# Attention scores as one plain float32 product instead of a product of high and low parts

## Chip, cores and metric

The kernel runs on one core of a Trainium2 chip. The metric is the device time of one execution in microseconds (us); of the kernel before three executions are known. The profile is one execution recorded by the hardware profiler. TensorE multiplies matrices, VectorE and ScalarE work on rows of elements (both read the results of TensorE), GpSimd does elementwise work on SBUF alone, and SyncE (SP) issues the loads and stores.

## The reference

x is 16 batches of 112 rows of 256, the context 16 batches of 375 rows of 256. The weights are 256 x 256.

```
q = layernorm(x) @ Wq.T + bq ;  k = ctx @ Wk.T + bk ;  v = ctx @ Wv.T + bv
x = x + softmax(q @ k.T) @ v
xn = layernorm(layernorm(x)) * gamma + beta
x = x + fake_quant_127(xn) @ ternary(weight).T     # one scale over the whole of xn
```

All is float32. The scale of the quantisation is the largest absolute value of the whole xn, so the last product can't start before every batch has been through the attention.

## The kernel before

Wq and Wk are multiplied into one matrix (L444), and the bias of q goes with it (L451), so that the scores are (layernorm(x) @ qk + qk_b) @ ctx.T: 112 x 256 by 256 x 375 for each batch, with the transposed context (ctx_t) as the right side. In the same way the values are taken last: probs @ ctx first (L426, written transposed as o_t), then o_t @ Wv (L399, "att").

Most products of TensorE are built from three fp32r products: a value is split into a high part, which is its fp32r rounding, and a low part, which is the rest, and high x high, high x low and low x high are summed in PSUM. The high part is a copy by ScalarE, the low part a subtraction by VectorE or GpSimd. This is done for xn_t and qk (L386), for o_t and Wv (L399) and for q and ctx_t (L366). The product of probs with ctx (L426), the product of the two weights (L444) and the transpositions are plain float32.

The work is a software pipeline written out by hand. Every engine runs a function tick(t, par); t is the batch whose ctx product is done in the tick, par the buffer of two. In tick t TensorE does, in this order: the transposition of probs(t) (L354), the scores of batch t+1 (L366), in even ticks q of batches t+2 and t+3 (L386), att of batch t-1 (L399), the transposition of xn(t+4) (L406), the transposition of z(t-3) (L417) and probs(t) @ ctx(t) (L426). In tick 0 the scores come ahead of the transposition. Ticks 4 to 11 are a hardware loop over pairs of ticks. The engines run only by semaphores; each takes its instructions in order, so an instruction that waits holds everything behind it.

The other engines' part of a tick, in order. ScalarE: o_t_hi(t-1) (L561), probs_t (L564), the affine step of batch t-4 (L553), in even ticks q_t_hi of two batches (L539), the exponentials of batch t+1 (L546), xn_t_hi (L532), and at the end the high copy of ctx_t of batch t+3 (L526), which waits for its load and for scores(t+1). VectorE: o_t_lo (L735), xn (L657), statistics of x (L666), the negative maximum of the scores (L687), z (L650), x + attention of batch t-1 (L761) with its statistics (L725, L729), in even ticks q_t_lo (two instructions, L641), the maximum of y (L784), xn_t_lo (L634). GpSimd: the reciprocal roots of both layernorms (L307 to L309, L320 to L322), x + bv (L313), and ctx_t_lo of batch t+3 (L296). The ctx_t_lo of batch 0 is made by VectorE (L807).

SP issues all loads in one order (L245 to L266): x in four parts (batches 0-1, 2-5, 6-9, 10-15), the weights wqk and wvf, bv, and for each batch ctx_t (128 partitions of 750, L239) and ctx (125 partitions of 768, L243). Each of these two has two buffers in SBUF. The load of ctx_t(b) waits until ctx_t_lo(b-2) has been made, the load of ctx(b) until the product of ctx(b-2) is done. In the loop the load of ctx(b) is followed by that of ctx_t(b+3).

After tick 15 come the affine step, the maximum over all batches, the rounding, the last product (L515) and the stores.

Of the kernel before, what the change touches and what calls it, by code (L numbers as in the profile page):

```python
# [7 lines left out]
BF16 = mybir.dt.bfloat16  # L8
# [15 lines left out]
def cross_attention_then_ternary_ffn(nc, x, ctx, ctx_t, wqk, wvf, bv, out):  # L24
# [12 lines left out]
    with ExitStack() as stack:  # L37
# [36 lines left out]
        SKE = SK + SK % 2  # L74
        ctx_t_hi, ctx_t_lo = sb("ctx_t_hi", [P, 2, KD, SKE], F32R), sb("ctx_t_lo", [P, 2, KD, SKE], F32R)
# [5 lines left out]
        q_t_hi, q_t_lo = sb("q_t_hi", [P, KD, 2, SQ], F32R), sb("q_t_lo", [P, KD, 2, SQ], F32R)  # L81
# [72 lines left out]
        q_t_in_psum, q_t_hi_ready, q_t_lo_ready = sem("q_t_in_psum"), sem("q_t_hi_ready"), sem("q_t_lo_ready")  # L154
        ctx_t_pad_ready, ctx_t_hi_ready, ctx_t_lo_ready = sem("ctx_t_pad_ready"), sem("ctx_t_hi_ready"), sem("ctx_t_lo_ready")
# [118 lines left out]
        def _(pool):  # L274
# [10 lines left out]
            if SKE > SK:  # L285
                for tile in (ctx_t_hi, ctx_t_lo):
                    for b in range(2):
                        nc.gpsimd.memset(tile[:, b, :, SK:SKE].bitcast(F32), 0.0).then_inc(ctx_t_pad_ready, 1)
            pool.wait_ge(half_ready, 3)

            def low_ctx_t(b, par):
                if have(b, 0, B - 1):
                    at_least(pool, ctx_t_hi_ready, b + 1)
                    if isinstance(b, int) and b == 1:
                        pool.wait_ge(ctx_t_lo_ready, 1)
                    nc.gpsimd.tensor_tensor(ctx_t_lo[:, par, :, 0:SK], ctx_t_sb[:, par, :].rearrange("p (k t) -> p k t", k=KD),  # L296
                                            ctx_t_hi[:, par, :, 0:SK].bitcast(F32), ALU.subtract).then_inc(ctx_t_lo_ready, 1)

            def tick(t, par):
                other = (par + 1) % 2  # L300
                if isinstance(t, int) and -2 <= t <= 0:
                    low_ctx_t(t + 3, other)
# [20 lines left out]
                if not (isinstance(t, int) and t <= 0):  # L323
                    low_ctx_t(t + 3, other)
# [23 lines left out]
        def _(pe):  # L348
# [108 lines left out]
            pe.wait_ge(ctx_t_pad_ready, 4)  # L457
# [63 lines left out]
        def _(act):  # L521
            def high_ctx_t(t, other):
                if have(t + 3, 0, B - 1):
                    at_least(act, ctx_t_in[other], landed(t + 3, other))
# [103 lines left out]
        def _(dve):  # L628
# [7 lines left out]

            def low_q_t(t, par):
                if par == 0 and have(t + 2, 0, B - 1):
                    for m in range(KD):
                        at_least(dve, q_t_hi_ready, q_chunks(t, m))  # L640
                        nc.vector.scalar_tensor_tensor(out=q_t_lo[:, m, :, :].rearrange("p b s -> p (b s)"),  # L641
                                                       in0=ps_q(t, m), scalar=qk_b[:, m:m + 1],
                                                       in1=q_t_hi[:, m, :, :].rearrange("p b s -> p (b s)").bitcast(F32),
                                                       op0=ALU.add, op1=ALU.subtract).then_inc(q_t_lo_ready, 1)
# [86 lines left out]
            def tick(t, par):  # L731
# [74 lines left out]
            dve.wait_ge(ctx_t_hi_ready, 1)  # L806
            nc.vector.tensor_tensor(ctx_t_lo[:, 0, :, 0:SK], ctx_t_sb[:, 0, :].rearrange("p (k t) -> p k t", k=KD),  # L807
                                    ctx_t_hi[:, 0, :, 0:SK].bitcast(F32), ALU.subtract).then_inc(ctx_t_lo_ready, 1)
            low_q_t(-2, 0)
# [77 lines left out]
```

## Time and profile before

| what | us |
|---|---|
| three executions | 115.97, 115.92, 115.39 (median 115.92) |
| span of the profiled execution, first to last instruction | 114.2 |
| TensorE busy, matmuls | 98.7 |
| VectorE busy | 89.5 |
| GpSimd busy | 67.9 |
| ScalarE busy | 62.2 |
| mean granted TensorE clock | 0.968 of full |

No time of the profiled execution itself is given beside its span; the median of the timed ones is 1.7 us above the span. Times in the rows below are microseconds from the start of the span. A busy matmul is not one at its peak, as matmuls are pipelined and overlap: the starts of two records tell more than the length of one. TensorE is PE, its weight load PEld, VectorE DVE, ScalarE ACT, GpSimd POOL, and SPq the issuing of a load. "x12" behind a row is the number of records merged into it, and the bracket at its end the idle time before it and what ended it.

### The profile page before, as it was taken

How to read it: one execution, taken by the hardware profiler on the slowest of the kernel's cores; microseconds unless marked ns; L12 is line 12 of the kernel's file. 1: busy time of each engine (PE TensorE's matmuls, PEld its weight loads, DVE VectorE, ACT ScalarE, POOL GpSimd, SP SyncE). 2: the span in 40 equal slices, each digit the busy share in tenths (PEclk: the TensorE clock that was granted, in tenths of full speed). 3: DMA queues.
4: the chain of work that ended last, by engine and by line, in shares of the span. 5: the costliest groups of instructions: out<-in, count | busy, mean ns of one | idle time of the engine just before them, and what ended most of it. 6: DMA issues, size and time to landing. Idle time of an engine off the chain costs nothing.

```text
span 114.2 us, 2489 instructions
## 1 busy us (share of the span) xinstructions
PE 98.7 (86%) x713; PEld 90.0 (79%) x713; DVE 89.5 (78%) x237; ACT 62.2 (54%) x160; POOL 67.9 (59%) x116
## 2 busy tenths in 40 slices
PE   6886879619999999998998998998999999999940
PEld 6766579418999899897997997987989998878520
DVE  0447983618989999999999999999788878669830
ACT  4034675443418185783965868483885575427320
POOL 3222840825698594788688877959869543207440
PEclk9999999985599999999999999999999999999999
DMA  4999699554425354434535354464522230000785
GB/s 104 273 315 297 159 224 269 155 177 157 143 105 159 107 195 148 153 89 186 170 136 171 138 172 135 137 200 143 164 111 85 85 120 0 0 6 0 229 251 162
DMA packets 8600, 17.23 MB, mean 151 GB/s; under 512 B 592, under 2 KB 4288, under 8 KB 8592
## 3 DMA queue, kind: packets, MB, share of 16 engines
q1 hardware_dynamic: 8592, 17.13, 49.4%
q8 instruction: 4, 0.07, 0.2%
q14 instruction: 4, 0.03, 0.1%
HBM read 15.29 MB, written 1.84 MB: 150 GB/s over the span
## 4 chain that ended last, share of the span: by engine, by line
DVE 27%; PE 27%; issue 15%; DMA 15%; POOL 6%; ACT 3%; DVEq 2%; POOLq 1%; SPq 1%; ACTq 0%
PE ps_o_t L426 9%; DMA ctx_t_sb<-ctx_t 8%; DMA x_sb<-x 7%; PE ps_scores L366 4%; DVE z L650 4%; PE ps_att L399 4%; DVE q_t_lo L641 3%; DVE x_sb L761 3%; DVE stats L725 3%; DVE xn L657 2%; DVE stats L666 2%; DVE neg_max L687 2%; PE ps_scores L433 2%; PE ps_probs_t L354 2%; POOL rstd L322 2%
## 5 line engine op out<-in xcount | busy, mean ns | idle before, releaser
L296 POOL TENSOR_TENSOR ctx_t_lo<-ctx_t_sb,ctx_t_hi 128x750 fp32r<-128x750 f32 x15 | 24.8, 1650 | 5.4 <-ACT ctx_t_hi L526 5.4
L426 PE MATMUL ps_o_t<-probs_t,ctx_sb 125*128 125x112 f32 x192 | 25.5, 285 | 0.3 <-issue 0.3
L426 PEld LDWEIGHTS ps_o_t<-probs_t,ctx_sb 125*128 125x128 f32 x192 | 23.9, 200 | 0.7 <-issue 0.7
L526 ACT CAST ctx_t_hi<-ctx_t_sb 128x750 fp32r<-128x750 f32 x16 | 13.2, 826 | 7.5 <-DMA ctx_t_sb<-ctx_t 7.5
L650 DVE TENSOR_SCALAR z<-x_sb,mv,rstd 112x256 f32<-112x256 f32 (+1 forms) x16 | 15.2, 949 | 1.1 <-issue 1.0
L546 ACT ACTIVATE probs<-ps_scores,neg_max 112x375 f32<-112x375 f32 x16 | 9.2, 574 | 12.4 <-DVE neg_max L687 12.4
L553 ACT ACTIVATE y_t<-ps_z_t,wvf_sb,gamma_n 128x112 f32 (+1 forms) x31 | 12.3, 454 | 3.5 <-PE ps_z_t L417 2.7
L313 POOL TENSOR_TENSOR xbv<-x_sb,bv_all 112x256 f32<-112x256 f32 x16 | 13.3, 834 | 0.0
L657 DVE TENSOR_SCALAR xn<-x_sb,mv,rstd 112x256 f32<-112x256 f32 (+1 forms) x16 | 11.9, 743 | 1.3 <-POOL rstd L309 1.2
L307 POOL TENSOR_TENSOR ve<-mv,eps 112x1 f32<-112x1 f32 x16 | 3.6, 227 | 15.4 <-DVE mv L670 15.4
L539 ACT ACTIVATE q_t_hi<-ps_q_t,qk_b 128x224 fp32r<-128x224 f32 x15 | 5.9, 443 | 9.3 <-PE ps_q_t L386 9.3
L320 POOL TENSOR_TENSOR ve<-mv,eps 112x1 f32<-112x1 f32 x16 | 3.1, 194 | 12.5 <-DVE mv L729 12.5
L366 PE MATMUL ps_scores<-ctx_t_hi,q_t_hi 128*112 128x376 f32 x32 | 9.7, 386 | 0.5 <-ACT q_t_hi L539 0.5
L666 DVE BATCH_NORM_STATS2 stats<-x_sb 112x6 f32<-112x256 f32 (+1 forms) x16 | 6.7, 418 | 4.2 <-DMA x_sb<-x 4.2
L309 POOL TENSOR_TENSOR rstd<-ve,minus_half 112x1 f32<-112x1 f32 x16 | 9.2, 576 | 1.3
L322 POOL TENSOR_TENSOR rstd<-ve,minus_half 112x1 f32<-112x1 f32 x16 | 9.2, 575 | 1.3
L354 PE MATMUL ps_probs_t<-ident,probs 112*125 112x112 f32 x48 | 8.6, 289 | 1.6 <-ACT probs L546 1.6
L735 DVE TENSOR_TENSOR o_t_lo<-ps_o_t,o_t_hi 128x224 fp32r<-128x224 f32 x16 | 6.1, 379 | 4.8 <-ACT o_t_hi L561 4.5
L399 PE MATMUL ps_att<-wv_hi,o_t_hi 128*112 128x256 f32 x32 | 6.9, 298 | 2.7 <-ACT o_t_hi L561 2.6
L687 DVE TENSOR_REDUCE neg_max<-ps_scores 112x1 f32<-112x375 f32 x16 | 8.5, 534 | 0.6 <-PE ps_scores L366 0.5
L354 PEld LDWEIGHTS ps_probs_t<-ident,probs 112*125 112x125 f32 x48 | 6.8, 197 | 2.4 <-ACT probs L546 2.1
L366 PE MATMUL ps_scores<-ctx_t_lo,q_t_hi 128*112 128x376 f32 x32 | 8.3, 343 | 0.0
(142 smaller groups left out, 234.8 us busy)
## 6 DMA issues: line engine op xcount, KB each, us to landing
ctx_t_sb<-ctx_t SPq DMA_DIRECT2D x16, 375.0 KB, 4.8
ctx_sb<-ctx SPq DMA_DIRECT2D x16, 375.0 KB
out<-out_sb SPq DMA_DIRECT2D x7, 224.0 KB, 2.6
x_sb<-x SPq DMA_DIRECT2D x2, 448.0 KB, 10.3
x_sb<-x SPq DMA_DIRECT2D x1, 672.0 KB, 10.9
wvf_sb<-wvf SPq DMA_DIRECT2D x1, 514.0 KB, 11.1
wqk_sb<-wqk SPq DMA_DIRECT2D x1, 513.0 KB, 4.2
x_sb<-x SPq DMA_DIRECT2D x1, 224.0 KB, 2.7
```

Of the source, the lines that this page charges most:

```text
L296: nc.gpsimd.tensor_tensor(ctx_t_lo[:, par, :, 0:SK], ctx_t_sb[:, par, :].rearrange("p (k t) -> p k t", k=KD), ctx_t_hi[:, par, :, 0:SK].bi ...
L313: nc.gpsimd.tensor_tensor(xbv[:, par, :], xb(t), bv_all[:, :], ALU.add).then_inc(xbv_ready, 1)
L322: nc.gpsimd.tensor_tensor(rstd2[:, p:p + 1], ve2[:, p:p + 1], minus_half[:, :], ALU.pow).then_inc(rstd2_ready, 1)
L354: last = nc.tensor.transpose(ps_probs_t[0:TP, j * SQ:(j + 1) * SQ], probs[:, par, j * TP:(j + 1) * TP], ident[0:SQ, 0:SQ])
L366: last = nc.tensor.matmul(ps_scores[other][0:SQ, 0:SKE], q[:, k, other, :], c[:, other, k, :], start=(i == 0 and k == 0), stop=(i == 2 and ...
L399: last = nc.tensor.matmul(ps_att[0:SQ, 0:D], o[:, k * SQ:(k + 1) * SQ], w[:, k, :], start=(i == 0 and k == 0), stop=(i == 2 and k == KD - 1))
L426: last = nc.tensor.matmul(ps_o_t[:, m * SQ:(m + 1) * SQ], ctx_sb[:, par, j, m * P:(m + 1) * P], probs_t[:, par, j, :], start=(j == 0), sto ...
L526: nc.scalar.copy(ctx_t_hi[:, other, :, 0:SK], ctx_t_sb[:, other, :].rearrange("p (k t) -> p k t", k=KD))\
L553: last = nc.scalar.activation(y_cols(b, k), ps_z_t[:, k * SQ:(k + 1) * SQ], ACT.Identity, bias=beta[:, k:k + 1], scale=gamma_n[:, k:k + 1])
L650: nc.vector.tensor_scalar(z[:, par, :], x1b(b), mv2[:, par, 0:1], rstd2[:, par:par + 1], ALU.subtract, ALU.mult).then_inc(z_ready, 1)
L657: nc.vector.tensor_scalar(xn[:, other, :], xb(t + 5), mv1[:, other, 0:1], rstd1[:, other:other + 1], ALU.subtract, ALU.mult).then_inc(xn_r ...
L687: nc.vector.tensor_reduce(neg_max[:, other:other + 1], ps_scores[other][0:SQ, 0:SK], AX.X, ALU.max, negate=True).then_inc(neg_max_ready, 1)
```

## The change

The scores are computed from q_t and ctx_t as they are, in float32: two products per batch (one for each half of the 256) where there were six. So the high and low parts of q_t and of ctx_t go, with their buffers, the padding to an even number of columns and their semaphores. ScalarE writes q_t once, where it wrote q_t_hi. A buffer of ctx_t is now free when the scores have read it, so its next load waits for the scores of batch b-2 (scores_ready), and the scores wait for the load itself. In SP's opening order ctx(1) and the last part of x stand ahead of ctx_t(2).

```diff
             def load_ctx_t(b, par):
-                at_least(sp, ctx_t_lo_ready, b - 1)
+                at_least(sp, scores_ready, b - 1)
                 sp.dma_start(ctx_t_sb[:, par, :], of_batch(ctx_t, b)).then_inc(ctx_t_in[par], 16)
...
             load_ctx(0, 0)
             load_x(2)
-            load_ctx_t(2, 0)
             sp.dma_start(bv_all[:, :], bv.partition_broadcast(SQ)).then_inc(bv_in, 16)
             load_ctx(1, 1)
+            load_x(3)
+            load_ctx_t(2, 0)
             load_ctx_t(3, 1)
-            load_x(3)
             load_ctx_t(4, 0)
...
-            def low_ctx_t(b, par):            # GpSimd, and its calls in tick
-                if have(b, 0, B - 1):
-                    at_least(pool, ctx_t_hi_ready, b + 1)
-                    if isinstance(b, int) and b == 1:
-                        pool.wait_ge(ctx_t_lo_ready, 1)
-                    nc.gpsimd.tensor_tensor(ctx_t_lo[...], ctx_t_sb[...], ctx_t_hi[...], ALU.subtract).then_inc(ctx_t_lo_ready, 1)
...
             def scores(t, other):
                 if have(t + 1, 0, B - 1):
-                    at_least(pe, ctx_t_lo_ready, t + 2)
+                    at_least(pe, ctx_t_in[other], landed(t + 1, other))
                     at_least(pe, probs_ready, t)
-                    for i, (q, c) in enumerate(((q_t_hi, ctx_t_hi), (q_t_hi, ctx_t_lo), (q_t_lo, ctx_t_hi))):
-                        for k in range(KD):
-                            if i != 1:
-                                at_least(pe, q_t_hi_ready if i == 0 else q_t_lo_ready, t + 1 - other + 1 + k)
-                            last = nc.tensor.matmul(ps_scores[other][0:SQ, 0:SKE], q[:, k, other, :], c[:, other, k, :],
-                                                    start=(i == 0 and k == 0), stop=(i == 2 and k == KD - 1))
+                    for k in range(KD):
+                        at_least(pe, q_t_ready, t + 1 - other + 1 + k)
+                        last = nc.tensor.matmul(ps_scores[other][0:SQ, 0:SK], q_t[:, k, other, :],
+                                                ctx_t_sb[:, other, k * SK:(k + 1) * SK], start=(k == 0), stop=(k == KD - 1))
                     last.then_inc(scores_ready, 1)
...
-            def high_ctx_t(t, other):         # ScalarE, and its calls in tick and ahead of tick 0
-                if have(t + 3, 0, B - 1):
-                    at_least(act, ctx_t_in[other], landed(t + 3, other))
-                    at_least(act, scores_ready, t + 2)
-                    nc.scalar.copy(ctx_t_hi[...], ctx_t_sb[...]).then_inc(ctx_t_hi_ready, 1)
...
-            def high_q_t(t, par):
+            def evacuate_q(t, par):
                 if par == 0 and have(t + 2, 0, B - 1):
                     for m in range(KD):
                         at_least(act, q_t_in_psum, q_chunks(t, m))
-                        nc.scalar.activation(q_t_hi[:, m, :, :].rearrange("p b s -> p (b s)"), ps_q(t, m),
-                                             ACT.Identity, bias=qk_b[:, m:m + 1]).then_inc(q_t_hi_ready, 1)
+                        nc.scalar.activation(q_t[:, m, :, :].rearrange("p b s -> p (b s)"), ps_q(t, m),
+                                             ACT.Identity, bias=qk_b[:, m:m + 1]).then_inc(q_t_ready, 1)
...
-            def low_q_t(t, par):              # VectorE, and its calls; the ctx_t_lo of batch 0 goes too
```

## Rows read from the trace of the kernel before

**Rows 1.** The chain that ended last: shares of the span by engine, by line.

```profile
DVE 27%; PE 27%; issue 15%; DMA 15%; POOL 6%; ACT 3%; DVEq 2%; POOLq 1%; SPq 1%; ACTq 0%
PE ps_o_t L426 9%; DMA ctx_t_sb<-ctx_t 8%; DMA x_sb<-x 7%; PE ps_scores L366 4%; DVE z L650 4%; PE ps_att L399 4%; DVE q_t_lo L641 3%; DVE x_sb L761 3%; DVE stats L725 3%; DVE xn L657 2%; DVE stats L666 2%; DVE neg_max L687 2%; PE ps_scores L433 2%; PE ps_probs_t L354 2%; POOL rstd L322 2%
```

**Rows 2.** Windows: start:end, length, busy us (records) per engine, PEclk, DMA share, GB/s.

```profile
20.20:25.35 5.15, 1.77 (x10) 1.41 (x10) 1.97 (x6) 2.21 (x7) 2.58 (x4) 0.97 0.52 169
25.35:31.80 6.45, 6.40 (x27) 6.05 (x28) 5.77 (x15) 2.69 (x8) 4.28 (x7) 0.50 0.46 140
40.20:80.10 39.90, 37.90 (x296) 35.70 (x297) 38.89 (x105) 26.79 (x74) 31.31 (x46) 1.00 0.48 156
80.10:93.00 12.90, 12.90 (x106) 12.57 (x104) 10.83 (x30) 9.24 (x25) 8.34 (x11) 1.00 0.33 110
93.00:114.20 21.20, 16.31 (x116) 12.65 (x114) 13.31 (x37) 8.30 (x18) 7.58 (x12) 0.99 0.31 94
```

**Rows 3.** Timeline of PE, ticks 8 and 9: start, length, record.

```profile
59.66 0.49 PE L354 MATMUL ps_probs_t<-ident,probs 112*125 112x112 f32 x3
...
61.62 0.48 PE L386 MATMUL ps_q_t<-xn_t_hi,qk_hi 128*128 128x224 f32 x2 [0.46 <-DVE xn_t_lo L634]
...
65.50 0.49 PE L354 MATMUL ps_probs_t<-ident,probs 112*125 112x112 f32 x3
...
65.76 0.57 PE L366 MATMUL ps_scores<-ctx_t_hi,q_t_hi 128*112 128x376 f32 x2
...
66.85 0.40 PE L399 MATMUL ps_att<-wv_hi,o_t_hi 128*112 128x256 f32 x2
...
69.28 0.49 PE L354 MATMUL ps_probs_t<-ident,probs 112*125 112x112 f32 x3
```

**Rows 4.** Timeline of PE and PEld, ticks 0 to 4.

```profile
18.42 1.50 PE L426 MATMUL ps_o_t<-probs_t,ctx_sb 125*128 125x112 f32 x12
...
25.35 0.74 PE L399 MATMUL ps_att<-wv_hi,o_t_hi 128*112 128x256 f32 x2 [2.56 <-ACT o_t_hi L561]
...
26.98 0.29 PEld L406 LDWEIGHTS ps_xn_t<-ident,xn 112*128 112x128 f32 x2 [0.37 <-DVE xn L657]
...
27.42 2.76 PE L426 MATMUL ps_o_t<-probs_t,ctx_sb 125*128 125x112 f32 x12
...
40.21 0.58 PE L354 MATMUL ps_probs_t<-ident,probs 112*125 112x112 f32 x3 [0.49 <-ACT probs L546]
```

**Rows 5.** Timeline of ACT at the start.

```profile
14.30 0.63 ACT L592 ACTIVATE w_abs<-wvf_sb 128x512 f32<-128x512 f32 x1 [0.97 <-DMA wvf_sb<-wvf]
...
24.14 0.82 ACT L526 CAST ctx_t_hi<-ctx_t_sb 128x750 fp32r<-128x750 f32 x1 [2.94 <-DMA ctx_t_sb<-ctx_t]
```

**Rows 6.** Timeline of all engines, ticks 4 to 6.

```profile
44.75 0.40 DVE L650 TENSOR_SCALAR z<-x_sb,mv,rstd 112x256 f32 x1
...
45.64 0.81 DVE L641 SCALAR_TENSOR_TENSOR q_t_lo<-ps_q_t,qk_b,q_t_hi 128x224 fp32r<-128x224 f32 x2
...
48.49 1.64 POOL L296 TENSOR_TENSOR ctx_t_lo<-ctx_t_sb,ctx_t_hi 128x750 fp32r<-128x750 f32 x1
...
48.81 1.47 DVE L650 TENSOR_SCALAR z<-x_sb,mv,rstd 112x256 f32 x1
...
50.85 0.27 SPq L243 DMA_DIRECT2D ctx_sb<-ctx  x1
```

**Rows 7.** Timeline of PE, product of the two weights.

```profile
5.93 1.04 PE L444 MATMUL ps_scores<-wqk_sb 128*128 128x256 f32 x4
```

**Rows 8.** Groups by line, L444: count, busy us, mean ns, idle before.

```profile
L444 PE MATMUL ps_scores<-wqk_sb 128*128 128x256 f32 x8 | 2.1, 383 | 0.0
```

**Rows 9.** Timeline of SP's issues, last part of x.

```profile
15.26 0.43 SPq L232 DMA_DIRECT2D x_sb<-x  x1
```

**Rows 10.** DMA issues of the page: KB each, median us to landing.

```profile
x_sb<-x SPq DMA_DIRECT2D x1, 672.0 KB, 10.9
```

**Rows 11.** Window in which one ctx load runs alone.

```profile
53.20:55.00 1.80, 1.80 (x19) 1.80 (x18) 1.80 (x4) 1.37 (x5) 1.48 (x2) 1.00 0.32 128
```

More of the change, by code:

```diff
@@ L7 @@
 F32R = mybir.dt.float32r
-BF16 = mybir.dt.bfloat16
 F16 = mybir.dt.float16
@@ L73, in cross_attention_then_ternary_ffn @@
         ctx_t_sb = sb("ctx_t_sb", [P, 2, KD * SK])
-        SKE = SK + SK % 2
-        ctx_t_hi, ctx_t_lo = sb("ctx_t_hi", [P, 2, KD, SKE], F32R), sb("ctx_t_lo", [P, 2, KD, SKE], F32R)
         ctx_sb = sb("ctx_sb", [TP, 2, KT, D])
@@ L80, in cross_attention_then_ternary_ffn @@
         xn_t_hi, xn_t_lo = sb("xn_t_hi", [P, KD, 2, SQ], F32R), sb("xn_t_lo", [P, KD, 2, SQ], F32R)
-        q_t_hi, q_t_lo = sb("q_t_hi", [P, KD, 2, SQ], F32R), sb("q_t_lo", [P, KD, 2, SQ], F32R)
+        q_t = sb("q_t", [P, KD, 2, SQ])
         probs = sb("probs", [SQ, 2, SK])
@@ L153, in cross_attention_then_ternary_ffn @@
         xn_ready, xn_t_in_psum, xn_t_hi_ready, xn_t_lo_ready = sem("xn_ready"), sem("xn_t_in_psum"), sem("xn_t_hi_ready"), sem("xn_t_lo_ready")
-        q_t_in_psum, q_t_hi_ready, q_t_lo_ready = sem("q_t_in_psum"), sem("q_t_hi_ready"), sem("q_t_lo_ready")
-        ctx_t_pad_ready, ctx_t_hi_ready, ctx_t_lo_ready = sem("ctx_t_pad_ready"), sem("ctx_t_hi_ready"), sem("ctx_t_lo_ready")
+        q_t_in_psum, q_t_ready = sem("q_t_in_psum"), sem("q_t_ready")
         scores_ready, neg_max_ready, probs_ready = sem("scores_ready"), sem("neg_max_ready"), sem("probs_ready")
@@ L284, in _ @@
             nc.gpsimd.memset(minus_offset[:, :], -OFFSET).then_inc(consts_ready, 1)
[L285 to L288, printed above, removed]
             pool.wait_ge(half_ready, 3)
-            def low_ctx_t(b, par):
-                if have(b, 0, B - 1):
-                    at_least(pool, ctx_t_hi_ready, b + 1)
-                    if isinstance(b, int) and b == 1:
-                        pool.wait_ge(ctx_t_lo_ready, 1)
-                    nc.gpsimd.tensor_tensor(ctx_t_lo[:, par, :, 0:SK], ctx_t_sb[:, par, :].rearrange("p (k t) -> p k t", k=KD),
-                                            ctx_t_hi[:, par, :, 0:SK].bitcast(F32), ALU.subtract).then_inc(ctx_t_lo_ready, 1)
             def tick(t, par):
                 other = (par + 1) % 2
-                if isinstance(t, int) and -2 <= t <= 0:
-                    low_ctx_t(t + 3, other)
                 if have(t + 6, 0, B - 1):
@@ L322, in tick @@
                     nc.gpsimd.tensor_tensor(rstd2[:, p:p + 1], ve2[:, p:p + 1], minus_half[:, :], ALU.pow).then_inc(rstd2_ready, 1)
-                if not (isinstance(t, int) and t <= 0):
-                    low_ctx_t(t + 3, other)
             for t in range(-6, 0):
@@ L379, in tick @@
                     at_least(pe, xn_t_lo_ready, t + 4)
-                    at_least(pe, q_t_lo_ready, t + 2)
+                    at_least(pe, q_t_ready, t + 2)
                     for m in range(KD):
@@ L456, in _ @@
             pe.wait_ge(qk_b_ready, 1)
-            pe.wait_ge(ctx_t_pad_ready, 4)
             tick(-1, 1)
@@ L521, in _ @@
         def _(act):
-            def high_ctx_t(t, other):
-                if have(t + 3, 0, B - 1):
-                    at_least(act, ctx_t_in[other], landed(t + 3, other))
-                    at_least(act, scores_ready, t + 2)
-                    nc.scalar.copy(ctx_t_hi[:, other, :, 0:SK], ctx_t_sb[:, other, :].rearrange("p (k t) -> p k t", k=KD))\
-                      .then_inc(ctx_t_hi_ready, 1)
             def high_xn_t(t, par):
@@ L567, in tick @@
                     affine(t - 4)
-                if isinstance(t, int) and t == 0:
-                    high_ctx_t(t - 1, par)
-                high_q_t(t, par)
+                evacuate_q(t, par)
                 exponentials(t, other)
                 high_xn_t(t, par)
-                high_ctx_t(t, other)
                 if isinstance(t, int) and t >= LOOP_END and have(t - 3, 0, B - 1):
@@ L582, in _ @@
                     high_xn_t(-3, 1)
-            high_ctx_t(-3, 0)
             act.wait_ge(qk_b_in_psum, 1)
@@ L586, in _ @@
             act.wait_ge(qk_b_ready, 1)
-            high_ctx_t(-2, 1)
-            high_q_t(-2, 0)
+            evacuate_q(-2, 0)
             high_xn_t(-2, 0)
@@ L635, in low_xn_t @@
                                             xn_t_hi[:, :, par, :].bitcast(F32), ALU.subtract).then_inc(xn_t_lo_ready, 1)
-            def low_q_t(t, par):
[L638 to L644, printed above, removed]
             def normalise(b, par):
@@ L768, in tick @@
                     x1_aggregate(t, other)
-                low_q_t(t, par)
                 if isinstance(t, int) and t - 4 == B - 1:
@@ L805, in _ @@
             next_xn(-3, 1)
[L806 to L809, printed above, removed]
             low_xn_t(-2, 0)
@@ L819, in _ @@
             weight_threshold()
-            low_q_t(0, 0)
             low_xn_t(0, 0)
```

## The prediction

> **What bounds the kernel now.** I read the chain of waits first, then the busy times stage by stage, then the engines' timelines at the two places where the chain changes hands.
>
> The chain [rows 1] is split evenly between VectorE and TensorE, 27% each, and 8% of it is one kind of load, the transposed context. So no engine bounds the whole. The stages [rows 2] say which bounds where. From 20.20 to 25.35 us TensorE works 1.77 of 5.15 us: the start waits. From 25.35 to 31.80 us it works all the time at a granted clock of 0.50, the lower level (1.2 GHz). In the steady stage, ticks 4 to 11 (40.20 to 80.10 us), VectorE is busy 38.9 of 39.9 us and TensorE 37.9. In ticks 12 to 14 (80.10 to 93.00 us) TensorE is busy throughout. What follows to 114.20 us holds nothing that the diff touches.
>
> A steady pair of ticks [rows 3] runs from 59.66 to 69.28 us, 5.84 us for the even tick and 3.78 for the odd one. TensorE's sole named wait in it is 0.46 us before the q product, for xn_t_lo of VectorE. VectorE is late because it stands still beside GpSimd: z takes 0.40 us alone and 1.47 us when GpSimd's ctx_t_lo (1.64 us) overlaps it [rows 6].
>
> At the start, ctx(0)'s product starts at 18.42 us and lasts 1.50, the att product of batch 0 starts only at 25.35 after 2.56 us of idling, for o_t_hi of ScalarE [rows 4]. ScalarE had stood 2.94 us at its high copy of ctx_t(3), whose load landed at 24.14 [rows 5], with o_t_hi behind that copy in its order.
>
> **What goes, what comes.** *Scores on TensorE.* Six fp32r products of 376 columns become two plain float32 products of 375. Before, a scores step takes 66.85 - 65.76 = 1.09 us, its first product's head included [rows 3]. The q.k weight product is the same kind of float32 product: four of them make eight records [rows 8], so two records each, and four records of 256 columns take 1.04 us [rows 7], with 0.383 us for one [rows 8]. So records start (1.04 - 0.383)/3 = 0.22 us apart, which is 0.32 us at 375 columns, and four are 1.29 us. With a head of some 0.06 us I take 1.35: 0.25 us more per batch, 16 x 0.25 = 4.0 us of TensorE. Bounds for one step: 1.15 us (the four records with no more spacing than 0.22 plus one full tail) to 1.52 (0.26 per 256 columns, scaled), so 0.06 to 0.43 more.
>
> *VectorE, GpSimd, ScalarE.* GpSimd loses its ctx_t_lo of 1.64 us per batch, VectorE the one of batch 0, and two q_t_lo (0.81 us together) per pair of ticks; its stalls of about 1.1 us go with ctx_t_lo [rows 6]. ScalarE loses a copy of 0.82 us per batch [rows 5]. VectorE was busy 38.9/4 = 9.7 us a pair; less 0.81 and two stalls it needs some 6.7, and TensorE is what is left. By itself that is worth only what TensorE waited.
>
> *Steady stage.* TensorE's pair without its wait is 9.62 - 0.46 = 9.16 us [rows 3], plus 2 x 0.25 is 9.66, so four pairs are 38.6 us. The other end is the busy sum, 37.9 + 8 x 0.25 = 39.9 us [rows 2], as if none of its stretched products shrank. I take 39.0, nearer the pair's own rows: 0.9 us less than the 39.9 before (between 1.3 less and no change). The steady stage gets no faster than this because the engine that is late next is TensorE, at once.
>
> *Ticks 12 to 14.* TensorE had no gap there, so three more scores steps cost 3 x 0.25 = +0.75 us (0.2 to 1.3). The rest is unchanged.
>
> *The loads.* This decides the start. Before, the buffer of ctx_t was free once its high and low parts were made; now it is free once the scores product has read it. So ctx_t(2) waits for scores(0), and the diff puts bv, ctx(1) and x's last part ahead of ctx_t(2) in SP's order. A load of ctx alone runs at a DMA share of 0.32, which is five engines of sixteen, and 128 GB/s [rows 11]: 375 KB take 384/128 = 3.0 us there, 25 of its 125 rows on each of the five, 0.12 us a row. Everything else spreads over sixteen. So those five engines lag, and what is queued behind a ctx lands only when they come to it. In the profile before, the last part of x (672 KB) was the end of that first queue: issued at 15.26 [rows 9], it landed 10.9 us later [rows 10], at 26.2. After the change the queue up to ctx_t(2) is the same set of loads less one ctx_t, eight rows on each engine or 8 x 0.12 = 1.0 us. So ctx_t(2) lands at 25.2 at the latest by this count. How far thinner traffic quickens ctx(1) I can't read from a row; I allow 0 to 2.0 us and take 0.8: 24.4 us (23.2 to 25.2).
>
> The Trainium skill (DMA: Bandwidth & Descriptors, section Why a DMA increments its semaphore by 16 and not by 1) goes a step further than the share of 0.32: a load is spread over the largest number up to 16 that divides the outer dimension, and such a load always takes the lowest-numbered engines. By that rule the five are the same for every ctx and the count stands; if they changed from load to load, ctx_t(2) would not be behind one engine's whole backlog, which is the second rival. No row shows the engines' numbers.
>
> When would scores(2) start if its load were there? The opening up to ctx(0)'s product is set by the load of wvf, for which ScalarE waited until 14.30 us [rows 5]; that load is issued ahead of all that moves. Its product ends at 18.42 + 1.50 = 19.92 [rows 4], and the transpositions of probs(1) follow, so 20.3. TensorE, in order, then stands at scores(2) from 20.3 to 24.4, with att(0), the transposition of xn(5) and ctx(1)'s product behind it: the old stall of 20.2 to 25.35 in another place. The gain from ScalarE's stall is handed to the load.
>
> As that idle stretch is longer than the one before it, I expect the clock to fall again as it did, to 0.50 from about 25.0 (0.97 over 20.20 to 25.35 is 0.3 us of it) to 31.8. At that clock twelve records of the ctx product took 2.76 us against 1.50 [rows 4], 1.84 times as long. Scores(2) runs 0.6 us at full and 0.75 x 1.84 = 1.4 at half clock, so att(0) starts at 26.4 against 25.35: 1.05 us later, which is 1.05/1.84 = 0.57 us of work by the clock's return. To tick 4 come two slower scores steps (+0.50); TensorE's waits of 0.49 for probs and 0.37/1.84 = 0.20 for xn [rows 4] go. Tick 4 starts 0.57 + 0.50 - 0.49 - 0.20 = 0.4 us later than 40.21.
>
> **Sum.** +0.4 (start) - 0.9 (ticks 4 to 11) + 0.75 (ticks 12 to 14) = +0.2 us on the profiled span of 114.2, which is 114.4. The median of the timed runs, 115.92, lies 1.7 us above the span; no separate time is given for the profiled execution, so I carry the difference over: 116.1 us. The case's own range is 115.2 to 117.4: the load's 23.2 to 25.2 moves it by -0.6 to +0.4 (half clock), the steady stage by -0.4 to +0.9, the scores price by -0.5 to +0.5 in ticks 12 to 14.
>
> **Rivals.** *The clock stays at 2.4 GHz.* For it: TensorE gets scores(2) and att(0) in one go at about the time at which the clock fell. Against it: it idles 4.1 us at a stretch where 2.56 us were enough. From att(0) to tick 4 the profile before took 14.86 us, less 0.86 of waits and less 6.5 x (1 - 1/1.84) = 3.0 of clock: 11.0. Then tick 4 is at 24.4 + 1.35 + 11.0 + 0.5 = 37.3, 2.9 us early, and the time 115.92 - 2.9 - 0.15 = 112.8 us.
>
> *ctx_t(2) is there in time.* If the five engines are not always the same, it lands about when it did and scores(2) starts at 20.3: tick 4 at 20.3 + 1.35 + 11.0 + 0.5 = 33.1, 7.1 us early, 108.7 us. Against it: ctx_t(3) landed at 24.14 [rows 5], long after a 3 us load; that fits one fixed backlog.
>
> *Slower: ctx comes late in every tick.* SP issues in order, and ctx(b+1) now stands behind ctx_t(b+3), which waits for scores(b+1), 1.8 us into tick b; with the issue 2.2 us. The ctx product starts some 8.1 us into tick b (4.03 + 5.63 less its own 1.5), so the load has about 5.9 us. A ctx issued at 50.85 [rows 6] was still on its five engines at 55.00 [rows 11] and needs some 2.2 us of start (53.20 - 50.85 is 2.35) and 3.0 of rows, 5.2 in all; behind a ctx_t 1.0 more if the engines are busy. From 5.9 us on, every microsecond adds one to each pair. At 6.4 us a pair is 0.5 longer, over five pairs 2.5 us: 118.6 us.
>
> **Chances.** Forecast (load late, clock falls) 0.52; clock stays 0.20; load in time 0.08; ctx late 0.13; 0.07 for shades between these. Within 0.5% (0.58 us, about what a measurement of this kernel can tell from no change) lie 115.34 to 116.50: 0.31, nearly all from the forecast. Faster: 0.20 + 0.08 + 0.06 from the forecast's low end and 0.02 from the shades, 0.36. Slower: 0.13 + 0.16 + 0.04, 0.33. Since the signs are mixed, the range reaches from the clock case to the ctx case, 112.3 to 118.4; the load in time and the worse half of ctx late are left out.
>
> **What would show it.** The scores line with four records per batch, 0.32 us apart, and no ctx_t_lo; z at about 0.40 us. A wait of TensorE for the load of ctx_t between 20 and 25 us, then a granted clock of 0.5 in the slices behind it; a pair of steady ticks at 9.7 us with VectorE well under 9 tenths. I am wrong if TensorE meets no such wait, if the clock stays at 1.0 through 25 to 32 us, or if TensorE waits for ctx_sb in the steady ticks.

## The result and the profile after

The changed kernel takes 123.59 us (median; 122.73 to 127.64 over four runs) against 115.94 us for the kernel before on the same chip (115.39 to 117.02): a ratio of 1.067, 95% interval 1.057 to 1.076. It is 7.7 us slower. All ratios in this text are formed from the runs within 1.5% of the fastest run of their kernel, while the medians are those of all runs. The forecast was 116.1 us in a range of 112.3 to 118.4; the measured time lies above the range, and the loss is larger than the one slower case allowed (118.6).

The page of the changed kernel, its busy times, the two lines of granted clock and DMA share, the chain, and the two costliest groups of TensorE:

```profile
span 121.8 us, 2345 instructions
...
PE 100.5 (83%) x681; PEld 84.2 (69%) x681; DVE 71.9 (59%) x220; ACT 51.9 (43%) x144; POOL 40.5 (33%) x97
...
PEclk9999999756999999999999999999999999999995
DMA  3999995314354434535345362534533130000685
...
PE 66%; DMA 16%; issue 8%; DVE 3%; ACT 2%; POOLq 1%; POOL 1%; SPq 1%; ACTq 0%
...
L403 PE MATMUL ps_o_t<-probs_t,ctx_sb 125*128 125x112 f32 x192 | 24.6, 278 | 7.8 <-issue 7.8
L343 PE MATMUL ps_scores<-ctx_t_sb,q_t 128*112 128x375 f32 x64 | 24.4, 505 | 6.2 <-DMA ctx_t_sb<-ctx_t 6.2
```

VectorE went from 27% of the chain [rows 1] to 3%, TensorE from 27% to 66%. The engine that bounded the steady stage is out of the way. But behind the bar of L403, the product of probs with ctx, stand 7.8 us in which TensorE was idle. The profile calls its releaser "issue", its word for a wait of which it shows no cause. To find the cause one has to set the engine's timeline beside that of SP. Stage by stage, in windows of the changed kernel (columns as in [rows 2]):

```profile
18.90:25.29 6.39, 0.22 (x3) 0.04 (x2) 1.52 (x5) 0.56 (x2) 0.00 (x0) 0.82 0.38 126
25.29:29.57 4.28, 4.28 (x12) 3.02 (x13) 1.06 (x3) 0.67 (x2) 0.14 (x1) 0.50 0.15 26
...
36.18:42.21 6.03, 4.25 (x31) 3.50 (x30) 3.61 (x13) 1.67 (x5) 2.97 (x8) 1.00 0.46 147
42.21:84.23 42.02, 38.51 (x282) 33.30 (x281) 29.43 (x95) 22.05 (x65) 15.83 (x36) 1.00 0.46 146
84.23:99.49 15.26, 13.69 (x99) 11.60 (x98) 8.87 (x24) 7.69 (x22) 3.72 (x8) 1.00 0.34 114
```

Ticks 4 to 11 are now 42.21 to 84.23 us, 42.02 us long; they were 39.90 [rows 2]. TensorE works 38.51 of them and VectorE only 29.43, so no engine is full: the stage waits for something else. Ticks 12 to 14 take 15.26 us against 12.90, and TensorE, which had no gap there before, has one of 1.57.

The same stretches, each cut at the start of the transpositions of probs that open a tick, in us:

| stretch | before | after |
|---|---|---|
| start of the trace to tick 3 | 35.79 | 36.18 |
| tick 3 | 4.42 | 6.03 |
| ticks 4 to 11 | 39.89 | 42.02 |
| ticks 12 to 14 | 12.90 | 15.26 |
| tick 15 to the end | 21.2 | 22.3 |
| span | 114.2 | 121.8 |

So the start, on which most of the prediction's working went, comes out 0.4 us later, and the loss is made behind it, in every odd tick. This is TensorE's timeline of the changed kernel, the ctx product of ticks 3, 5, 7, 9, 11, 13 and 15, with the idle time ahead of it in brackets:

```profile
40.81 1.56 PE L403 MATMUL ps_o_t<-probs_t,ctx_sb 125*128 125x112 f32 x12 [1.78 <-issue]
...
50.93 1.56 PE L403 MATMUL ps_o_t<-probs_t,ctx_sb 125*128 125x112 f32 x12 [0.52 <-issue]
...
61.33 1.56 PE L403 MATMUL ps_o_t<-probs_t,ctx_sb 125*128 125x112 f32 x12 [0.79 <-issue]
...
72.30 1.56 PE L403 MATMUL ps_o_t<-probs_t,ctx_sb 125*128 125x112 f32 x12 [1.27 <-issue]
...
82.83 1.56 PE L403 MATMUL ps_o_t<-probs_t,ctx_sb 125*128 125x112 f32 x12 [0.93 <-issue]
...
94.26 1.56 PE L403 MATMUL ps_o_t<-probs_t,ctx_sb 125*128 125x112 f32 x12 [1.57 <-issue]
...
102.21 1.56 PE L403 MATMUL ps_o_t<-probs_t,ctx_sb 125*128 125x112 f32 x12 [0.96 <-issue]
```

And these are two issues of SP's queue in tick 4 (start, length, issue), with four windows of the changed kernel before the product at 50.93:

```profile
44.14 0.34 SPq L235 DMA_DIRECT2D ctx_t_sb<-ctx_t  x1
44.68 0.28 SPq L239 DMA_DIRECT2D ctx_sb<-ctx  x1
...
45.80:46.20 0.40, 0.40 (x6) 0.40 (x5) 0.00 (x0) 0.40 (x2) 0.40 (x2) 1.00 1.05 398
...
48.00:49.00 1.00, 1.00 (x6) 0.58 (x4) 0.95 (x5) 1.00 (x4) 0.74 (x2) 1.00 0.33 132
...
49.60:49.80 0.20, 0.20 (x4) 0.20 (x3) 0.20 (x1) 0.00 (x0) 0.00 (x0) 1.00 0.18 72
49.80:50.00 0.20, 0.20 (x4) 0.20 (x4) 0.20 (x2) 0.05 (x1) 0.00 (x0) 1.00 0.01 0
```

Read it from the left. Tick 4 begins at 42.21. SP stands at the load of ctx_t until scores(5) has read the buffer, and issues it at 44.14. The load of ctx for the next tick is behind it in the same queue and goes out at 44.68, 2.47 us into the tick, although its own buffer comes free with the end of the product of tick 3, at the tick's start. First ctx_t runs on all engines (a share of 1.05 with 398 GB/s), then ctx alone on five (0.33, 132 GB/s), until its last rows at 49.8 us. The product that needs it starts at 50.93, 6.25 us after the issue, and TensorE had stood ready 0.52 us by then. In ticks 3, 7, 9, 11 and 13 the same interval, ctx issued to product started, is 7.3 us (33.48 to 40.81), 6.5 (54.80 to 61.33), 7.1 (65.19 to 72.30), 6.7 (76.17 to 82.83) and 7.9 (86.41 to 94.26).

That is the slower rival of the prediction, ctx late behind the wait of ctx_t, and the third of its own signs of being wrong. Up to here it rests on where things stand in two timelines. The experiments take its cause away.

### The profile page after: what moved, and what is told of

The parts are those of the page before. It is cut to its first block, busy times and chain, and to the rows that moved or that the text cites. A ratio compares the mean times of both kernels' runs of the same rounds, so it can differ in the third digit from the quotient of the medians.

```text
span 121.8 us, 2345 instructions
## 1 busy us (share of the span) xinstructions
PE 100.5 (83%) x681; PEld 84.2 (69%) x681; DVE 71.9 (59%) x220; ACT 51.9 (43%) x144; POOL 40.5 (33%) x97
## 4 chain that ended last, share of the span: by engine, by line
PE 66%; DMA 16%; issue 8%; DVE 3%; ACT 2%; POOLq 1%; POOL 1%; SPq 1%; ACTq 0%
PE ps_o_t L403 18%; PE ps_scores L343 17%; PE ps_att L376 10%; DMA ctx_t_sb<-ctx_t 10%; PE ps_q_t L363 7%; DMA x_sb<-x 6%; PE ps_probs_t L333 4%; PE ps_z_t L394 3%; PE ps_xn_t L383 2%; PE ps_scores L410 1%; POOLq L36 1%; POOL out_sb L323 1%; DVE y_r L793 1%; ACT y_t L522 1%; ACT ffn_sb L580 1%
## 5 line engine op out<-in xcount | busy, mean ns | idle before, releaser
L403 PE MATMUL ps_o_t<-probs_t,ctx_sb 125*128 125x112 f32 x192 | 24.6, 278 | 7.8 <-issue 7.8
L343 PE MATMUL ps_scores<-ctx_t_sb,q_t 128*112 128x375 f32 x64 | 24.4, 505 | 6.2 <-DMA ctx_t_sb<-ctx_t 6.2
L403 PEld LDWEIGHTS ps_o_t<-probs_t,ctx_sb 125*128 125x128 f32 x192 | 22.8, 193 | 9.2 <-issue 9.1
L343 PEld LDWEIGHTS ps_scores<-ctx_t_sb,q_t 128*112 128x112 f32 x64 | 10.5, 184 | 11.2 <-DMA ctx_t_sb<-ctx_t 6.4
L530 ACT CAST o_t_hi<-ps_o_t 128x224 fp32r<-128x224 f32 x16 | 5.5, 346 | 19.7 <-PE ps_o_t L403 19.7
L294 POOL TENSOR_TENSOR xbv<-x_sb,bv_all 112x256 f32<-112x256 f32 x16 | 11.7, 734 | 0.0
L716 DVE SCALAR_TENSOR_TENSOR x_sb<-ps_att,inv_sum,xbv 112x256 f32<-112x256 f32 (+1 forms) x16 | 7.7, 482 | 6.2 <-PE ps_att L376 6.2
L508 ACT ACTIVATE q_t<-ps_q_t,qk_b 128x224 f32<-128x224 f32 x15 | 6.0, 444 | 11.4 <-PE ps_q_t L363 11.4
L376 PE MATMUL ps_att<-wv_hi,o_t_hi 128*112 128x256 f32 x32 | 9.3, 374 | 0.1
L598 DVE TENSOR_TENSOR xn_t_lo<-ps_xn_t,xn_t_hi 128x224 fp32r<-128x224 f32 x16 | 6.0, 376 | 4.3 <-ACT xn_t_hi L501 4.3
L363 PE MATMUL ps_q_t<-xn_t_hi,qk_hi 128*128 128x224 f32 x30 | 7.6, 335 | 0.2 <-DVE xn_t_lo L598 0.2
L501 ACT CAST xn_t_hi<-ps_xn_t 128x224 fp32r<-128x224 f32 x16 | 5.5, 343 | 5.2 <-PE ps_xn_t L383 5.2
```

Source lines behind the costliest of these rows:

```text
L343: last = nc.tensor.matmul(ps_scores[other][0:SQ, 0:SK], q_t[:, k, other, :], ctx_t_sb[:, other, k * SK:(k + 1) * SK], start=(k == 0), stop ...
L363: last = nc.tensor.matmul(ps_q(t, m), w[:, k, m * P:(m + 1) * P], xt[:, k, :, :].rearrange("p b s -> p (b s)"), start=(i == 0 and k == 0), ...
L376: last = nc.tensor.matmul(ps_att[0:SQ, 0:D], o[:, k * SQ:(k + 1) * SQ], w[:, k, :], start=(i == 0 and k == 0), stop=(i == 2 and k == KD - 1))
L403: last = nc.tensor.matmul(ps_o_t[:, m * SQ:(m + 1) * SQ], ctx_sb[:, par, j, m * P:(m + 1) * P], probs_t[:, par, j, :], start=(j == 0), sto ...
L716: nc.vector.scalar_tensor_tensor(out=x1b(t - 1), in0=ps_att[0:SQ, 0:D], scalar=inv_sum[:, other:other + 1], in1=xbv[:, other, :], op0=ALU. ...
```

## The experiments

Each experiment is timed against the kernel before on the same chip: 116.6 us for the first four, 115.77 for the last four. So a time of the first four and one of the last four differ by 0.8 us before any edit.

**ctx ahead of ctx_t in every tick.** The late release stays, and so does the scores product. But each ctx_t is loaded two batches ahead instead of three: the ctx_t that now stands ahead of ctx(b) in SP's order waits for scores(b-1), which are done before ctx(b)'s own buffer comes free.

```diff
-        CTX_T_AHEAD = 3
+        CTX_T_AHEAD = 2
...
-            load_ctx_t(4, 0)
```

> The kernel after the change, with ctx_t loaded two batches ahead instead of three, so that in SP's order ctx(b) stands ahead of ctx_t(b+2) and never behind a wait for scores that come later. Theory 1 (ctx is issued late because it stands behind the wait of ctx_t for the scores): TensorE's waits ahead of the ctx product in odd ticks (7.8 us in seven ticks) fall under 1 us, a steady pair of ticks is 9.6 to 9.7 us, the span some 114.5 and the time 116 us (115 to 117.5). Theory 2 (the five engines of a ctx load are full, a tick's ctx and ctx_t need more than a tick on them): the order changes nothing, 122 to 124 us. Theory 3 (the wait is not for the load but for something that the float32 products slow): also 122 to 124 us.

It took 116.51 us (ten runs, 114.49 to 117.33), 7.1 us less than the changed kernel. The ratio to the kernel before is 0.984 (0.978 to 0.990); it rests on three of the ten runs, and by the medians the two kernels are level. The profile is of a run of 116.50 us. Waits of TensorE in this kernel (for what, us in total, times, longest), two issues of SP in tick 5, and two windows:

```profile
PE ps_scores L342 <- DMA ctx_t_sb<-ctx_t: 7.2, 1, 7.2
...
PE ps_o_t L402 <- issue: 1.0, 1, 1.0
...
47.11 0.29 SPq L239 DMA_DIRECT2D ctx_sb<-ctx  x1
48.70 0.34 SPq L235 DMA_DIRECT2D ctx_t_sb<-ctx_t  x1
...
41.41:78.93 37.52, 37.52 (x282) 33.09 (x281) 28.55 (x93) 22.01 (x65) 16.25 (x37) 1.00 0.54 165
78.93:92.40 13.47, 13.47 (x100) 11.57 (x98) 10.14 (x29) 7.68 (x22) 4.32 (x9) 1.00 0.42 138
```

ctx goes out 0.34 us after its tick's start (46.77) instead of 2.47, and the waits in the odd ticks are gone but for one in tick 15. Ticks 4 to 11 take 37.52 us, all of it TensorE's work. Over ticks 3 to 14 this kernel needs 55.02 us (4.03 us for tick 3, 37.52, 13.47) and the changed one 63.31: the queue's order costs 8.3 us. The scores product is the same in both, so the time was not lost in it. The wait for the first ctx_t stayed, as it should: nothing ahead of it was touched.

**The late release alone.** The kernel before with its own products and copies, in which only the release of the ctx_t buffer is put where the change puts it.

```diff
-                at_least(sp, ctx_t_lo_ready, b - 1)
+                at_least(sp, scores_ready, b - 1)
```

> The kernel before, all products in high and low parts, with one line changed: the load of ctx_t(b) waits for scores(b-2) as it does after the change. Theory 1: TensorE now waits ahead of the ctx product in odd ticks here too, 3 to 7 us in all, and the start loses up to 2 us more as ctx_t(2) and ctx_t(3) are issued later; 119 to 124 us. Theory 2: the engines carry the same loads as before, so only the start is later, 116 to 118 us. Theory 3: no waits ahead of the ctx product, 116 to 118 us.

120.13 us (six runs, 118.16 to 124.68); the ratio is 1.017 (1.011 to 1.022), from three of the six. TensorE's waits in it:

```profile
PE ps_o_t L426 <- DMA ctx_sb<-ctx: 4.3, 3, 2.0
PE ps_o_t L426 <- issue: 2.8, 4, 2.1
```

Ahead of the ctx product TensorE now waits seven times, 7.1 us, as the changed kernel does, without one scores product having been altered; here the profile names the load of ctx for three of them. So the release is what makes ctx late. It costs this kernel less than the 8.3 us above; a part of the waits falls, I take it, into time in which TensorE waited for VectorE anyway. That part was not measured by itself, and the profile is of the longest of the six (124.68 us), in which the clock falls behind two of these waits, so its sums are to be read for the kind of wait, not for the size.

**x's last part behind two loads of ctx_t.** This touches the other wait, that of scores(2) at the start.

```diff
-            load_x(3)
             load_ctx_t(2, 0)
             load_ctx_t(3, 1)
+            load_x(3)
```

> The kernel after the change, with the last part of x issued behind ctx_t(2) and ctx_t(3) instead of ahead of them. If ctx_t(2) lands late because it is queued behind that part of x and ctx(1) on the five engines of ctx: x's last part is 42 rows of 1 KB on each of them, about 2 us, so scores(2) starts at some 23.2 us instead of 25.3, and the time is 1 to 3 us less (120.5 to 122.5), more if the clock stays up. If the order of issue does not matter: 25.3 us and 123.6 us as they are.

122.39 us with runs from 116.85 to 124.29: too far apart for a ratio. In its profile scores(2) starts at 23.21 instead of 25.29:

```profile
23.21 2.84 PE L343 MATMUL ps_scores<-ctx_t_sb,q_t 128*112 128x375 f32 x4 [4.95 <-DMA ctx_t_sb<-ctx_t]
...
PE ps_o_t L403 <- issue: 6.5, 7, 2.1
```

Two microseconds are won at the start, and the seven waits behind it remain. So these are two separate losses.

**ctx on sixteen engines.** Each ctx load of 125 rows is issued as 112 and 13 rows; nothing else of the changed kernel moves, so ctx still stands behind ctx_t's wait.

```diff
-                sp.dma_start(ctx_sb[:, par, :, :]..., of_batch(ctx_rows, b)).then_inc(ctx_in[par], 16)
+                for lo, hi in ((0, 112), (112, TP)):
+                    sp.dma_start(ctx_sb[lo:hi, par, :, :]..., of_batch(ctx_rows, b)[lo:hi]).then_inc(ctx_in[par], 16)
...
-                    at_least(pe, ctx_in[par], landed(t, par))
+                    at_least(pe, ctx_in[par], 2 * landed(t, par))
```

> The kernel after the change, with each ctx load issued as two, 112 rows and 13 rows, so that most of it can spread over sixteen engines instead of five. Theory 1 and theory 2: ctx lands within some 4 us of its issue, the waits ahead of the ctx product go (7.8 us), and at the start no engine has a long backlog, so ctx_t(2) lands at 18 to 20 us, scores(2) starts before 21 us and the clock stays at full; tick 4 starts at some 33 to 35 us instead of 42.2, and the time is 107.5 to 112 us. Theory 3: the start gains, the odd ticks still wait, 114 to 117 us.

110.45 us (four runs, 108.46 to 111.51), 5% under the kernel before by the medians. Its clock line, TensorE's wait at the start and the group of the ctx product, which waits no more:

```profile
PEclk9999999959999999999999999999999999999997
...
PE ps_scores L344 <- DMA ctx_t_sb<-ctx_t: 3.4, 1, 3.4
...
L404 PE MATMUL ps_o_t<-probs_t,ctx_sb 125*128 125x112 f32 x192 | 24.0, 275 | 0.0
```

No wait for ctx is left, with the queue's order unchanged. The lateness of ctx therefore needs both: a release 2.5 us into the tick, and a load that moves on five engines. Taking away either is enough. It also helps the start: the wait for ctx_t falls from 6.2 to 3.4 us. That fits ctx loads which no longer hold up what is queued on those five engines.

**SP's order alone.** ctx ahead of ctx_t, and x's last part behind two loads of ctx_t; no load is split.

> ctx_first with x's last part behind the transposed context of batches 2 and 3: SP's order alone, no load is split. x_last showed scores(2) 2.1 us earlier; if this is carried through to the end now that no odd tick waits, the time is 2 us under ctx_first: 114.5 (113.5 to 115.5), about 1.5 us under the kernel before. If the stall passes on to x's last part, 116.5 as ctx_first.

112.44 us, ratio 0.965 (0.953 to 0.977). The wait at scores(2) shrinks from 7.2 us in the first experiment to 2.6 and x's last part lands 8.7 us after its issue (19.9 there). I expected 114.5; 112.44 is 4 us under the first experiment where I had counted two. The two chips differ by 0.8 us, and the wait at scores(2) is 4.6 us shorter.

**Idle products in the wait.** The first experiment, with products ahead of scores(2) whose results nobody reads, so that TensorE works while it waits. This is to price the fall of its clock.

```diff
+                    if isinstance(t, int) and t == 1:
+                        keep_warm(ps_att, 24)
```

> ctx_first with 24 idle products ahead of scores(2) in tick 1, so that TensorE works while it waits for the transposed context of batch 2. If the fall of the clock behind that wait is what costs the start (my price: 6.5 us at the lower level, 3.0 us of it lost), the clock stays at the full level from 26 to 33 us and the span is 3 us shorter than that of ctx_first (114.7): 111.7, time about 113.5. If the start is bound by loads whatever the clock (what TensorE gains it waits for at the next load, xn or probs), less than 1 us is gained: 115.5 to 116.5.

113.71 us, ratio 0.979 (0.972 to 0.987), and the expected span (111.7, got 111.8). TensorE's timeline in this kernel, then windows from scores(2) to tick 3 in this one and in the first experiment:

```profile
19.46 5.54 PE L411 MATMUL ps_att<-ones 128*128 128x128 f32 x48
25.80 1.52 PE L344 MATMUL ps_scores<-ctx_t_sb,q_t 128*112 128x375 f32 x4 [0.80 <-DMA ctx_t_sb<-ctx_t]
...
25.80:34.57 8.77, 8.77 (x64) 7.67 (x64) 6.41 (x19) 3.41 (x11) 4.16 (x10) 1.00 0.51 159
```

```profile
26.80:30.70 3.90, 3.90 (x11) 2.64 (x12) 0.99 (x3) 0.44 (x1) 0.00 (x0) 0.51 0.24 88
30.70:37.38 6.68, 6.68 (x55) 6.13 (x53) 5.83 (x19) 2.96 (x11) 4.65 (x11) 1.00 0.51 150
```

With 24 idle products (48 records) in the wait the clock stays at the upper level (1.00), and scores(2) to tick 3 takes 8.77 us; without them the clock is at 0.51, the lower level, for 3.90 us, and the same work takes 10.58. The fall costs 1.8 us. My price was 3.0, so a third of the span's gain came from elsewhere: the load landed 1.0 us earlier in this run (25.80 against 26.80). The size of the expected gain was right, its cause only in the larger part.

**The three together.** ctx on sixteen engines, ctx ahead of ctx_t, x's last part behind two loads of ctx_t.

> The changed kernel with ctx loaded as 112 + 13 rows, ctx ahead of the transposed context in every tick, and x's last part behind the two transposed loads. Theory 1 (the loss was loads only: ctx late behind the transposed load's wait, and the transposed context of batch 2 late behind the lagging engines): no wait at scores(2) of more than 0.5 us, TensorE's clock at full level through 20 to 35 us, no wait ahead of a ctx product, tick 4 about 3 us before that of ctx_16_engines (36.1 there); span about 105, time 107 (105 to 109). Rival (the stall at the start is only handed on, to x's last part or to the xn products): a new wait of 2 to 3 us ahead of an xn transposition or x1 sum, span about 108, time as ctx_16_engines, 110.

105.74 us (104.64 to 106.06), ratio 0.908 (0.900 to 0.916): faster than both kernels, and a little better than expected. Busy times, the clock, and the ctx and scores groups of its page, then three windows:

```profile
PE 97.0 (93%) x681; PEld 82.8 (79%) x681; DVE 72.3 (69%) x220; ACT 52.0 (50%) x144; POOL 40.6 (39%) x97
...
PEclk9999999999999999999999999999999999999996
...
L403 PE MATMUL ps_o_t<-probs_t,ctx_sb 125*128 125x112 f32 x192 | 24.0, 275 | 0.0
L343 PE MATMUL ps_scores<-ctx_t_sb,q_t 128*112 128x375 f32 x64 | 23.0, 480 | 0.0
...
34.20:34.60 0.40, 0.40 (x6) 0.40 (x5) 0.40 (x2) 0.00 (x0) 0.00 (x0) 1.00 0.87 346
...
32.30:69.82 37.52, 37.52 (x283) 33.09 (x281) 28.55 (x93) 22.06 (x65) 16.29 (x37) 1.00 0.57 166
69.82:83.29 13.47, 13.47 (x99) 11.57 (x98) 10.15 (x29) 7.70 (x22) 4.33 (x9) 1.00 0.44 129
```

Both waits are at 0.0, the clock does not fall, and TensorE is busy 93% of the span. A ctx issued at 32.62 us moves at a share of 0.87 and 346 GB/s, where it had 0.32 and 128 [rows 11]. The stall at the start did not pass on to x's last part or to xn, which was the rival.

**The kernel before with ctx on sixteen engines.** How much of the last result is the loads alone?

> The kernel before with its ctx load alone split into 112 + 13 rows; the products stay as they were. If the spread load helps either kernel alike (by the start alone), its stall of 2.56 us ahead of att(0) and the fall of the clock go: about 4 us less, 112 us, and the ticks 4 to 11 stay at 39.9 us, bound by VectorE. If the spread load is worth something only where the plain product left TensorE to wait for it, the time stays at 116. Either way the pair of ticks stays near 9.7 us here against 9.38 with the plain product, so that the plain product is worth some 1.2 us in ticks 4 to 11 and loses 0.75 in ticks 12 to 14 once loads are out of the way: ctx_16_engines should be 1 to 2 us faster than this kernel.

110.92 us, ratio 0.958 (0.950 to 0.966). I had expected 112. Three windows: from the transpositions of batch 2 to tick 4, ticks 4 to 11, ticks 12 to 14:

```profile
24.09:35.70 11.61, 9.71 (x74) 8.77 (x72) 10.90 (x28) 5.31 (x15) 8.70 (x15) 1.00 0.47 134
...
35.70:75.08 39.38, 37.69 (x297) 35.68 (x297) 38.42 (x103) 27.34 (x75) 31.16 (x46) 1.00 0.51 156
75.08:87.87 12.79, 12.79 (x106) 12.46 (x104) 12.23 (x31) 8.38 (x24) 8.50 (x12) 1.00 0.41 119
```

Nearly half of what the last kernel gains on the kernel before comes from the loads and would be had without the plain product. The rest is 110.92 to 105.74, 5.2 us. By stages of the two profiles: ticks 4 to 11 go from 39.38 (VectorE full, 38.42) to 37.52 (TensorE full), -1.9 us; ticks 12 to 14 from 12.79 to 13.47, +0.7; tick 4 begins at 32.30 instead of 35.70, -3.4, as the ticks with high and low parts are held by VectorE and GpSimd there (10.90 and 8.70 busy of 11.61) and take 11.61 where the plain product takes 9.19 (23.11 to 32.30). The two kernels also differ in SP's order, so the -3.4 is the plain product together with that order; the two later stages hold no load that TensorE waits for. One expectation stays open: the changed kernel with only the split load was to be 1 to 2 us under this one. Its 110.45 is 6.2 us under the kernel before on its chip, and 110.92 is 4.9 under it here, so 1.3 us between them; but they ran on two chips, and the former has no ratio with an interval. Its ctx_t(2) still comes 3.4 us late; in the kernel with all three, where x's last part stands behind that load, it does not.

## Why the prediction was wrong

*The step that failed* is the rival "ctx comes late in every tick": it had the right mechanism and place, but a chance of 0.13, and the forecast's own sum has no term for it. It was priced at 2.5 us and cost 9.6 (8.3 in ticks 3 to 14, 1.3 behind them). Two terms of its sum were mis-sized.

The need, issue of ctx to its product, was put at 5.2 us: 2.2 of start and 3.0 of rows, and 1.0 more behind a ctx_t only "if the engines are busy". In tick 4, behind a ctx_t, the last rows come 5.12 us after the issue (44.68 to 49.8). So 5.2 was a good figure for the rows, but rows are not the end of a load. Until the product started another 1.13 us passed (49.8 to 50.93), and that term is missing from the sum. The Trainium skill (Perfetto Trace Analysis, section DMA Instruction — HWDGE (DVE, Sync)) has its place: an engine's last descriptor writes the semaphore only after the write before it is confirmed, and the waiting instruction goes when the increments of all engines have come through. The 1.13 us agree with it in kind; they were measured at one load, the one whose end no other load overlaps. In tick 7, where the next load follows at once, the rows end near 60.5 us, some 0.8 before the product.

The allowance was put at 5.9 us (8.1 less 2.2): the issue came 2.47 us into the tick, and TensorE stood ready 5.73 us after it (50.41). So 5.73 against 6.25 in the best tick, where 5.9 against 5.2 was counted. A margin of +0.7 was in truth -0.5. With its 1.0 for a busy queue the prediction had 6.2 at hand, over its own allowance, and still gave the case little weight.

In the other odd ticks it is worse. The issue comes 2.2 to 2.5 us into the tick ahead each time, but the load then takes 6.5 to 7.9 us instead of 6.25. The next load of ctx_t is issued before ctx's rows are through (59.62 us in tick 7); that this is what slows them is not shown. And I added "0.5 us a pair, over five pairs": it is six odd ticks between tick 3 and tick 14, and tick 15 besides. The waits named in them sum to 6.86 us (1.78, 0.52, 0.79, 1.27, 0.93, 1.57) and cost 8.3, by the first experiment. The chain shows why the cost is larger than the bracket; the first product after a wait takes 0.22 us longer along the chain than the same product without one. Of that, 0.16 us is the stretch by which its start overlaps the record ahead when it does not wait (46.23 against 46.39), and its twelve records take 0.06 us more (50.93 to 52.33, against 46.23 to 47.57):

```profile
46.39 1.34 PE ps_o_t L403 x12
...
48.06 1.27 PE ps_scores L343 x4
...
50.41 0.52 issue
50.93 1.56 PE ps_o_t L403 x12
```

Six times 0.22 is 1.3, and 6.86 + 1.3 is 8.2.

*The scores product* was sized well: +0.25 us a step was taken. In ticks 12 to 14, which TensorE fills before and after, three steps make 13.47 - 12.90 = 0.57, or 0.19 each (by the first experiment, where no wait disturbs them). In the chain a step takes 1.27 us where 1.35 was forecast.

*The steady stage* was forecast at 39.0 us (38.6 to 39.9). Without the waits it is 37.52, outside that range. TensorE was the next bound, as said, but its pair was taken as 9.16 us, the 9.62 less the one wait of 0.46 that has a name [rows 3]. With 2 x 0.19 taken off, the undisturbed pair of 9.38 leaves 9.0: the wait of 0.46 had cost more than its bracket, as the waits above do. From the start of the last scores product to that of the q product it is 0.95 us there (60.67 to 61.62), and 0.33 in tick 4 (41.32 to 41.65), where TensorE does not wait.

*VectorE and GpSimd.* z takes 406 ns in the median, as it does alone [rows 6]; VectorE is busy 29.4 us of 42.0, well under 9 tenths, as forecast; that is 7.4 us a pair, where 6.7 was counted.

*The start* came out near the forecast, which had tick 4 0.4 us later than before: tick 3 begins at 36.18 against 35.79, and tick 4 would have begun at 40.2, as before, without the wait for ctx. But this is luck, as two errors cancel. The load was due at 24.4 us, at the latest 25.2; scores(2) started at 25.29, and at 26.80 and 25.80 in two kernels whose order of SP is the same up to that load. The clock was to fall about 25.0 and come back at 31.8: it fell during the wait (0.82 on the mean over 18.90 to 25.29) and was back by 29.57 (0.98 from there to tick 3), so TensorE worked 4.3 us at the lower level and not 6.5. The rivals "clock stays" and "load in time" are both refuted for the changed kernel by the wait of 6.17 us and the 0.50 behind it.

*The sum again with measured terms.* Tick 4 without its wait at 36.18 + 4.03 = 40.2, ticks 4 to 11 37.5, ticks 12 to 14 13.5, the rest 21.0 (83.29 to 104.3 in the kernel with all three): 112.2 us of span, 2.0 under the kernel before. The waits for ctx add 8.3 and, in tick 15 and behind it, 1.3 (22.3 against 21.0): 121.8, the measured span. By these terms the change without its waits for ctx is worth 2 us of span, and the loads that it delays turn that into a loss of 7.6.

## What to carry to other kernels

When a change removes the copy of a buffer, ask when the buffer now comes free, and then look at the queue that refills it: what stands behind that wait in the same queue inherits the delay, whatever its own buffer does. Count a load's need from its issue to the start of its consumer in a row of the trace, not to its last rows, and where need and allowance are within a microsecond of each other give the late case a chance that fits. A wait can cost more than its bracket (here 0.22 us more), and it repeats in every round.

## What the runs showed of the hardware that I had not expected

- Splitting a load of 125 rows into 112 and 13 raised its share from 0.32 to 0.87 and 128 to 346 GB/s, and was worth 4.2% to the kernel before, whose steady stage did not wait for that load: its one gap ahead of the ctx product, 0.29 us in tick 11, comes 8.6 us after that load's issue. Most of the gain lay at the start: tick 4 begins at 35.70 us instead of 40.21. The rule of the Trainium skill used in the prediction (DMA: Bandwidth & Descriptors, section Why a DMA increments its semaphore by 16 and not by 1) agrees: 112 is divided by 16, and of 125 the largest such number is 5. The Trainium skill (DMA: Bandwidth & Descriptors, section Rules for kernel authors) advises against two transfers to separate halves of the partitions, because both already run on all sixteen engines. Here the single transfer ran at a share of 0.32, and the measurement decides for two.
- A load's landing at the start moves from run to run: scores(2) started at 26.80 and at 25.80 us in two kernels with the same loads (the first experiment and the one with idle products, on two chips).
- The first product of TensorE after a wait took 1.56 us of the chain for 1.34 (twelve records), without any change of the granted clock (1.00); 0.16 of it is overlap with the record ahead that is lost, 0.06 the records themselves.
